# Moving the second attention of an eight-stage transformer kernel wholly into one interleaved list

### What does this kernel compute?

```
# stage 1: the first attention
x = x + tanh(g_xattn[0]) * L0_xattn(layernorm(x), ctx_1024, ...)
# stage 2: 32 experts, every token takes its best two
rw = softmax(x @ router_w.T);  w = top-2 of rw, zero elsewhere
out = sum over e of (x * w[:, e]) @ W[e]
x = x + tanh(g_ffn[0]) * L0_ffn(layernorm(x))
# stage 3: the second attention, B, NQ, NK, D, H = 2, 512, 154, 128, 16
q = (query @ Wq + bq).reshape(b, nq, H, HD).transpose(0, 2, 1, 3)
k = (key @ Wk + bk).reshape(b, nk, H, HD).transpose(0, 2, 1, 3)
v = (value @ Wv + bv).reshape(b, nk, H, HD).transpose(0, 2, 1, 3)
logits = einsum('bhqd,bhkd->bhqk', q, k) * SCALE + attn_bias
logits = where(safe_mask[:, None, None, :], -inf, logits)
out = einsum('bhqk,bhkd->bhqd', softmax(logits, axis=-1), v)
x = x + tanh(g_xattn[1]) * (out.transpose(0, 2, 1, 3).reshape(b, nq, d) @ Wo + bo)
# stage 4: a low-rank feed-forward; then a third attention, an fp8 layer,
# a fourth attention and a second mixture of experts
x = x + tanh(g_ffn[1]) * (gelu(layernorm(x) @ U1 @ V1 + b1) @ U2 @ V2 + b2)
```

### What was edited?

The steps 0 to 25 move from `walk` into the list `MIDDLE`. Between them stand the last eight expert units of q = 3 (13 and 14 both after step 5, 15 after step 6) and nine events: the copy of the mixed experts (`mix 3`), the transposes back (`back 3`), the addition to x (`add 3`), and for q = 5 the statistics, the normalisation, the transposes (`turn 5`), the query product, the split (`split 5`) and the bias row (`row 5`). From step 6 instead of step 8 on, the scores of a unit are issued one step ahead. Within a step the sums, the evacuation and the end of a pair of token tiles come before the transposes; the sums, the turning of sums, the expansion and the evacuation come one step later than before, and the addition to x has an event of its own one step after the product that it reads.

```
@@ -51,6 +51,7 @@
 
 
 BESIDE = 8
+AHEAD = 6
...
@@ -77,29 +78,36 @@
         if lag < k <= 2 * n + lag and k > first:
             yield "collect", *unit(s, k - lag - 1)
 
-        for i in range(k + (s == 2 and k > BESIDE), k + (s == 2 and k >= BESIDE) + 1):
+        for i in range(k + (s == 2 and k > AHEAD), k + (s == 2 and k >= AHEAD) + 1):
             if i < 2 * n:
                 yield "feed", *unit(s, i)
         if k < 2 * n:
             yield "scores", *unit(s, k)
+        pairs = [(2 * s + pair // 2, pair % 2, k - ((pair + 1) * n // 2 - 1)) for pair in range(4)]
+        if s > 0:
+            for q, p, since in pairs:
+                if since == 3:
+                    yield "sums", q, p
+                if since == v_last + 1:
+                    yield "evacuate", q, p
+                if since == end:
+                    yield "finish", q, p
+                if since == end + 1:
+                    yield "add", q, p
         if s == 0 and 2 <= k < 2 * n + 2:
             yield "normalise", *unit(s, k - 2)
         if lag <= k < 2 * n + lag:
             yield "transpose", *unit(s, k - lag)
-        for pair in range(4):
-            since = k - ((pair + 1) * n // 2 - 1)
-            q, p = 2 * s + pair // 2, pair % 2
-            if s > 0 and since == 2:
-                yield "sums", q, p
-            if s > 0 and since == 4:
+        for q, p, since in pairs:
+            if s > 0 and since == 5:
                 yield "turn sums", q, p
-            if s > 0 and since == 6:
+            if s > 0 and since == 7:
                 yield "expand", q, p
             if v_first <= since <= v_last:
                 yield "values", q, (p, since - v_first)
-            if since == v_last:
+            if s == 0 and since == v_last:
                 yield "evacuate", q, p
-            if since == end:
+            if s == 0 and since == end:
                 yield "finish", q, p
     if last > first and lag < last <= 2 * n + lag:
         yield "collect", *unit(s, last - lag - 1)
@@ -120,11 +128,6 @@
 
 
 def head_steps(q):
-    if q == 4:
-        for k in range(BESIDE):
-            yield from steps(2, k, k + 1)
-            yield "expert", 3, 16 - BESIDE + k
-        return
     k0 = q % 2 * UNITS[q // 2]
     yield from steps(q // 2, k0, k0 + 2)
 
@@ -132,7 +135,7 @@
 def rest_steps(q, part):
     s, n = q // 2, UNITS[q // 2]
     if q % 2 == 0:
-        cuts = (2, 4, 6, n) if s == 0 else (BESIDE, BESIDE + 1, BESIDE + 2, n)
+        cuts = (2, 4, 6, n)
     else:
         first = tail_end(s)
         cuts = (first, first + 2, first + 4, second_tail(s))
@@ -173,9 +176,13 @@
 
 
 MIDDLE = """
-    stats 6, step 26, norm 6, step 27, turn 6, step 28, step 29, step 30, step 31,
+    step 0, expert 8, step 1, expert 9, step 2, expert 10, step 3, expert 11, step 4, expert 12,
+    step 5, expert 13, expert 14, step 6, expert 15, step 7, mix 3, step 8, back 3, step 9, add 3, stats 5, step 10,
+    norm 5, turn 5, step 11, project 5, step 12, split 5, step 13, row 5, step 14, step 15, step 16, step 17,
+    step 18, step 19, step 20, step 21, step 22, step 23, step 24, step 25,
+    step 26, stats 6, step 27, norm 6, turn 6, step 28, step 29, step 30, step 31,
     head 6, gelu 6, step 32, step 33, step 34, q1 6, step 35, scale 8, step 36, tail 6, step 37, stats 8, step 38,
-    step 39, norm 8, step 40, turn 8, step 41,
+    step 39, norm 8, step 40, turn 8, step 41, step 42,
     stats 7, head 8, norm 7, turn 7, project 8, head 7, gelu 7, exps 8, q1 7, probs 8, tail 7,
     stats 9, share 8, tail 8, norm 9, turn 9, stats 10, head 9, norm 10, top 10, turn 10, project 9, exps 9, bias 10,
     probs 9, share 9, tail 9, stats 11, norm 11, turn 11, scale 10, tail 10, stats 12, norm 12, turn 12, scale 11, bias 11,
@@ -191,8 +198,8 @@
         yield what, int(n)
 
 
-LN_AT = {q: q for q in range(6)}
-LN_AT.update({q: 6 + i for i, q in enumerate([n for what, n in middle_steps() if what == "norm"] + [13, 14, 15])})
+LN_AT = {q: q for q in range(5)}
+LN_AT.update({q: 5 + i for i, q in enumerate([n for what, n in middle_steps() if what == "norm"] + [13, 14, 15])})
 LN_ORDER = sorted(LN_AT, key=LN_AT.get)
 
 
@@ -287,10 +294,8 @@
 
     turn(0)
     project(0)
-    for q in (*range(5), 12):
+    for q in (*range(4), 12):
         if q == 12:
-            head(5)
-            tail(4)
             middle()
         head(q)
         if 0 < q < 12:
...
@@ -1357,20 +1355,23 @@
                 wait_t_read(pe, ("amax_t", q))
                 end_t(mm(bank[:, 0:1], ones[0:1, :], am2[0:1, i:i + 1], start=True, stop=True), key)
 
+            def turn_back(q):
+                key = ("fin", q)
+                bank = begin_t(key)
+                pe.wait_ge(o_free, O_USE[q, 0] + 1)
+                for tt in range(TILES):
+                    last = nc.tensor.transpose(bank[:, 128 * tt:128 * tt + 128], o_mixed[:, 128 * tt:128 * tt + 128],
+                                               ident)
+                end_t(last, key)
+
             def tail(q):
                 b, k = q % 2, kind(q)
                 if k == "attn":
                     run_steps(tail_steps(q))
                 elif k == "moe0":
-                    for n in range(13, 16) if q == 2 else ():
+                    for n in range(13, 16):
                         expert_unit(q, n)
-                    key = ("fin", q)
-                    bank = begin_t(key)
-                    pe.wait_ge(o_free, O_USE[q, 0] + 1)
-                    for tt in range(TILES):
-                        last = nc.tensor.transpose(bank[:, 128 * tt:128 * tt + 128], o_mixed[:, 128 * tt:128 * tt + 128],
-                                                   ident)
-                    end_t(last, key)
+                    turn_back(q)
                 elif k == "lowrank":
                     wait_t_read(pe, ("q1", q))
                     tokens_major(("fin", q), lambda tt: q1[:, 128 * tt:128 * tt + 128], v2b[:, :])
@@ -1396,8 +1397,14 @@
                         run_steps(steps(2, n, n + 1))
                     elif what == "turn":
                         turn(n)
-                    elif what == "project" and n == 12:
+                    elif what == "project" and n in (5, 12):
                         project(n)
+                    elif what == "expert":
+                        expert_unit(3, n)
+                        if n + LEAD < 16:
+                            spread(3, n + LEAD)
+                    elif what == "back":
+                        turn_back(n)
                     elif what == "head":
                         head(n)
                     elif what == "q1":
...
@@ -1617,7 +1622,7 @@
                         scale_values(q, n)
                     elif what == "collect":
                         copy_turned(nc.vector, copy, q, n)
-                    elif what == "finish":
+                    elif what == "add" or what == "finish" and layer(q) == 0:
                         t0 = TILES * (q % 2) + 2 * n
                         add_to_x(q, ("fin", q, n), range(t0, t0 + 2), 256)
 
@@ -1765,6 +1770,27 @@
                 quantise(xnT[i][:, :], fsc[:, 4:5], (fq[:, 0, :], fq[:, 1, :]), x8[:, i, :], quant_ready)
                 dve.wait_ge(quant_ready, i + 2)
 
+            def take_query(q):
+                key = ("q", q)
+                wait_t_full(dve, key)
+                bias = {1: bq1, 3: bq3}[layer(q)]
+                free_t(v.tensor_scalar(qT[:, :], t_bank(key)[:, :], bias, 8.0 ** -0.5, ALU.add, ALU.mult), key)
+
+            def split_query(q):
+                done = split12 if q == 12 else split
+                first = 0 if q == 12 else 3 * STACKS[q]
+                wait_t_read(dve, ("q", q))
+                for saved in parts_saved:
+                    dve.wait_ge(saved, 16 * STACKS[13 if q == 12 else q])
+                if q == 13:
+                    wait_s_full(dve, "qs", 3)
+                v.tensor_copy(parts[:, 0, :], qT[:, :]).then_inc(done, 1)
+                dve.wait_ge(done, first + 1)
+                link(v.tensor_tensor(left[:, :], qT[:, :], parts[:, 0, :], ALU.subtract))
+                v.tensor_copy(parts[:, 1, :], left[:, :]).then_inc(done, 1)
+                dve.wait_ge(done, first + 2)
+                v.tensor_tensor(parts[:, 2, :], left[:, :], parts[:, 1, :], ALU.subtract).then_inc(done, 1)
+
             def project(q):
                 k = kind(q)
                 if k == "fp8":
@@ -1774,25 +1800,10 @@
                 if k == "attn2":
                     add_row(q)
                 if k in ("attn", "attn3") and q >= 2:
-                    key = ("q", q)
-                    wait_t_full(dve, key)
-                    bias = {1: bq1, 3: bq3}[layer(q)]
-                    free_t(v.tensor_scalar(qT[:, :], t_bank(key)[:, :], bias, 8.0 ** -0.5, ALU.add, ALU.mult), key)
-                    if q == 12 or q in STACKS:
-                        done = split12 if q == 12 else split
```

(42 more changed lines are left out.)

### What does the profiler show before the change?

One profiled execution on the slowest core, in us unless ns is written; L12 is line 12 of the kernel. 1 busy time (PEld: TensorE's weight loads), 2 busy tenths in 40 slices (PEclk: granted clock), 3 DMA queues, 4 the chain that ended last, 5 costly groups with the idle time before them and its releaser, 6 DMA issues.

```text
span 515.9 us, 5464 instructions
## 1 busy us (share of the span) xinstructions
PE 396.6 (77%) x1726; PEld 211.4 (41%) x1726; DVE 284.1 (55%) x691; ACT 206.0 (40%) x647; POOL 52.9 (10%) x50
## 2 busy tenths in 40 slices
PE   3968888699989985477577877553663988989996
PEld 3657877354434443244344344331221113233332
DVE  2453443744858875756754433637676444476443
ACT  1437661425200484588686124200300348314321
POOL 5023338011000000000000000000000000000000
PEclk9988998799999997686869768555765599989999
DMA  7980000022004051863000003000005000000000
GB/s 259 372 226 0 1 0 2 0 63 55 15 0 92 11 145 53 140 160 98 0 2 1 1 0 118 21 1 25 0 0 104 3 3 4 1 0 1 20 0 22
DMA packets 30692, 26.03 MB, mean 50 GB/s; under 512 B 2177, under 2 KB 29042, under 8 KB 30530
## 3 DMA queue, kind: packets, MB, share of 16 engines
q1 hardware_dynamic: 28904, 24.67, 18.0%
q10 hardware_dynamic: 1760, 1.01, 0.6%
HBM read 23.37 MB, written 2.19 MB: 50 GB/s over the span
## 4 chain that ended last, share of the span: by engine, by line
PE 57%; DVE 17%; ACT 12%; issue 5%; DMA 5%; POOL 2%; SPq 1%; DVEq 0%; ACTq 0%; POOLq 0%
PE psO L1179 9%; ACT probs L2129 6%; PE psS L1207 6%; PE psT L959 3%; PE psO L976 2%; PE psS L936 2%; DMA parts_scratch<-parts 2%; PE psS L1167 2%; DVE negmax L1586 2%; PE psS L1196 2%; DVE xn L1540 2%; PE psS L1077 2%; ACT pT L2009 2%; PE psO L1228 2%; PE psT L1305 2%
## 5 line engine op out<-in xcount | busy, mean ns | idle before, releaser
L2129 ACT ACTIVATE probs<-scores_sb,negmax 128x154 f32<-128x154 f32 x136 | 62.0, 565 | 42.3 <-DVE negmax L1586 42.3
L1179 PE MATMUL psO<-pT,experts 128*128 128x512 f32 x128 | 62.0, 610 | 0.0
L2381 POOL TENSOR_TENSOR rstd<-vareps,expo 128x4 f32<-128x4 f32 x16 | 16.1, 1008 | 360.5 <-DVE vareps L1532 360.5
L1736 DVE TENSOR_TENSOR pT<-psS,xnT 128x1024 f32<-128x1024 f32 x32 | 38.7, 1223 | 22.3 <-PE psS L1167 19.1
L959 PE MATMUL psT<-const,probs 128*128 128x128 f32 x192 | 37.5, 328 | 7.2 <-ACT pT L2009 5.6
L1629 DVE TENSOR_REDUCE negmax<-psS 128x4 f32<-128x616 f32 x32 | 24.4, 796 | 20.7 <-PE psS L1077 20.1
L1207 PE MATMUL psS<-xnT,experts 128*128 128x512 f32 x72 | 35.6, 618 | 0.0
L2009 ACT ACTIVATE xnT<-psT 128x512 f32<-128x512 f32 x16 | 9.6, 603 | 63.9 <-PE psT L1305 63.9
L959 PEld LDWEIGHTS psT<-const,probs 128*128 128x128 f32 x192 | 30.4, 212 | 11.5 <-ACT pT L2009 9.2
L2129 ACT ACTIVATE probs<-psS,negmax 128x154 f32<-128x154 f32 x64 | 26.8, 552 | 16.5 <-DVE negmax L1586 16.5
L1179 PEld LDWEIGHTS psO<-pT,experts 128*128 128x128 f32 x128 | 23.5, 195 | 20.3 <-issue 18.6
(11 more groups left out here) (275 smaller groups left out, 702.3 us busy)
## 6 DMA issues: line engine op xcount, KB each, us to landing
bias<-in_fside SPq DMA_DIRECT2D x8, 1232.0 KB, 7.0
early<-parts_scratch SPq DMA_DIRECT2D x21, 128.0 KB, 4.1
experts<-in_w_exp SPq DMA_DIRECT2D x1, 2048.0 KB, 11.6
parts_scratch<-parts SPq DMA_DIRECT2D x9, 128.0 KB, 1.7
sq<-in_sq SPq DMA_DIRECT2D x1, 704.0 KB, 12.8
phi<-in_phi SPq DMA_DIRECT2D x1, 616.0 KB, 11.2
experts<-in_w1T SPq DMA_DIRECT2D x1, 576.0 KB, 3.9
experts<-in_w3T SPq DMA_DIRECT2D x1, 576.0 KB, 4.9
```

Source lines behind the costliest of these rows:

```text
L1179: last = mm(psO[:, :], w_exp0[:, e, :], weighed[n % 4][:, i, :], start=e == 0, stop=e == E0 - 1)
L1736: v.tensor_tensor(weighed[n % 4], src, xnT[q % 2][:, :].unsqueeze(1).broadcast_to([128, 2, HT]), ALU.mult).then_inc(s_free[S_USE[q, n][0]], 1)
L2129: last = a(probs[:, ring, :, g], src[:, g, 0:SK], ACT.Exp, bias=negmax[:, ring, g:g + 1], accum_out=totals[:, g:g + 1])
```

### How long did it take before?

| what | value |
|---|---|
| time, median of 3 executions | 514.87 us (511.91 to 518.09) |
| profiled execution, its own time | 517.89 us |
| span of the profiled execution | 515.9 us |
| mean granted TensorE clock, share of full | 0.842 |
| busy: TensorE (PE), VectorE (DVE), ScalarE (ACT), GpSimd (POOL) | 396.6, 284.1, 206.0, 52.9 us |
| ACT busy in the 10 us from 200 and from 270 us | 5.08 and 8.85 us |
| PE busy and granted clock in the 10 us from 210 us | 6.30 us, 0.50 |
| PE busy and granted clock in the 10 us from 240 us | 8.73 us, 0.97 |

### What happened to the run time?

New time over old: 0.9732, so faster.

The changed kernel takes 502.53 us (501.08 to 503.45), against 516.41 us for the kernel before on the same chip: a ratio of 0.9732, 95% interval 0.9691 to 0.9773. It is 2.7% faster. The profiled execution took 503.45 us with a span of 501.5 us.

What follows compares the result with a forecast made beforehand. The prediction held that where the change acts no engine is full and the order of the list binds. Its terms, 8 + 3 - 1.5 = 9.5 us won, gave 505.4 us, between 499.5 and 511.5.

Steps and rivals of the forecast that it cites:

- 8 us up to unit 16: Up to unit 16: interleaving takes away VectorE's queue waiting, so the unit stands at about 218.5 instead of 226.69, 8 us won.
- The waiting of about 12 us: Units 7 to 10: their bias sums lie 21.1 us apart, about 12 us of it waiting that interleaving can take away.
- the stack ready by 218: Before unit 16: last reads of the stack end at 215.3; contention or later splitting may make that 218.
- 3 us behind unit 16: Behind unit 16: the separate addition to x takes away two waits of about 2 us, counted as 3 us in all.
- the later evacuation: End of each pair: it delays this and, with a later split, the 8 us are given back, 517 us; no own chance.
- 1.5 us for later hand-over and lower clock: Last steps and denser work: hand-over one step later and part of the work at a lower clock, 1.5 us lost.

### Why the prediction came true in its number and was wrong in its cause

**The main cause.** The gain of 2.7% (502.53 us against 516.41, ratio 0.9732, 0.9691 to 0.9773) comes mainly from the order of the events within a step, not from interleaving the query chain. With only the old order within a step put back the kernel took 512.82 us, so that 10.3 of the 13.9 us were lost. With only the list put back, the whole expert tail and query chain in one block again, it took 502.38 us (0.9667 to 0.9849). Against the kernel before, that kernel changes the order and the early scores alone, and its trace shows where these win: 3.0 us up to unit 16 and 7.5 us from there to unit 31 (53.2 and 90.5 us behind unit 0, 56.2 and 101.0 before). Within the order the larger part is that the sums of a pair of token tiles (the softmax sums), their turning (a small transposing product) and their expansion (the product that spreads them) come one step later: with these alone put back it took 509.12 us (6.6 us more). The evacuation (VectorE scales the values out of PSUM), one step later, comes second: put back together with the sums the time was 513.23 us, put back alone 505.67 us, whose interval (0.9712 to 0.9845) overlaps that of the changed kernel. These parts were only undone one by one beside the new list. That the order carries the gain is shown by the times; how it does so is read from single waits.

**How the sums cost time.** The two PSUM banks for transposes are used in turn, and ScalarE empties most of them behind four exponentials each. The turned sums take one more. One step earlier they stand just ahead of the query product and of the transposes for the next stage, and those wait for the bank: 1.7 us at unit 12 and 2.8 us at the transposes, in the trace with the sums put back. VectorE stood 4.8 us for the query product there and 2.3 us in the changed kernel. Unit 16 comes 1.3 us later there and unit 31 5.7 us, so the first wait is worth some 1.3 us and the second is the largest one found of the 4.4 us behind it; the rest was not traced to single waits. Of the two, the kernel before has only the second, with 1.62 us. Its query product did not wait, since it stood far ahead of the first turned sums.

**How the evacuation costs time.** In VectorE's queue it stood ahead of the next unit's bias sum, and it waits for the last value product, which in TensorE's queue stands behind the scores and transposes of the step. When TensorE waits for the stack at unit 16, VectorE stands with it: with the evacuation alone put back TensorE waited 2.58 us for the stack and VectorE 6.10 us in front of the evacuation, and unit 16 came 52.1 us behind unit 0 instead of 49.0. The kernel before has no wait for the stack there, and its evacuations wait only 0.9 to 1.0 us each: this large wait, too, belongs to the old order beside the new list. The Trainium skill says the same of the queues (PSUM — Partial Sum Buffer, section Engine vs sequencer instructions): those of ScalarE, VectorE and GpSimd are strict first in, first out, and matmuls start in program order; the traces agree, with this 6.10 us.

**Step by step.**
- The prediction took 8 us up to unit 16 from VectorE no longer waiting in its own queue behind the experts, the normalisation and the query product. In its start this was right: the waits of 4.30 and 3.49 us became 0.59 and 2.32, and unit 12 stood 8.0 us closer to unit 0. Up to unit 16, 7.2 us were left (56.2 to 49.0 us behind unit 0). But this is the step that failed, because the gain was put on the list: with the old order in the steps the list and the early scores win 1.8 us at unit 16 (54.4) and 3.1 us at the query product of q = 12 (the fourth attention), and with the new order the list's removal costs 4.2 us at unit 16 and 0.9 us at that product (178.5 against 177.6). The waiting of about 12 us that the prediction read from the trace was worth 0.9 us at that point.
- The lead meets the stack. The split stood at 207.0 before and at 208.1 after, and TensorE now stands 2.80 us for the stack in front of the scores of unit 16, which it did not before: the stack, not the units ahead of it, sets unit 16. With the split moved directly behind the query product the kernel took 497.97 us. With the split there and the list in one block it took 502.38 us, so the list is worth some 4 us once the split is not held back. The intervals overlap (0.9572 to 0.9740 and 0.9667 to 0.9849), so this is likely and not shown.
- It had the stack ready by 218 from a row that ends at 215.3. That row shows the issue of the reads, not their landing: in the changed kernel the issue ended at 216.25 and the data was there at 219.60. Unit 16 stood at 220.4 instead of 218.5.
- It took 3 us behind unit 16 from the separate addition to x. Units 16 to 31 went from 44.8 to 39.0 us, 5.8 us, and not by the addition: with the product and the addition put back the time was 503.62 us and this stretch 39.8 us, though waits of 0.90 and 1.25 us were back in front of the additions. The sums, which carry most of that part (put back alone, 43.4 us), were in the diff and not in the sum, and the later evacuation was named only as something that could cost time. The granted clock of the stretch was 0.73 before and 0.82 after; what part of the 5.8 us is the clock was not separated.
- It took off 1.5 us for later hand-over and lower clock. From unit 31 to the query product of q = 12 nothing changed (89.9 and 89.6 us), and the profiled execution won some 2 us behind it, where the granted clock was 0.95 before and 1.00 after in the 27 us around the second mixture of experts. Such differences of the clock are also found between kernels that take the same time (0.92 and 1.00 behind unit 31, with and without the list), so they are not put down to the change.
- The number, 505.4 us, was 2.9 us from the measured 502.5, and that is partly luck. The sum was 8 + 3 - 1.5 = 9.5 us, where 13.9 were won; 1.5 us of this miss do not show, since the sum started from 514.87 us and the kernel before took 516.41 in the comparison. The 8 us came out near the 7.2 at unit 16, but these took both parts (1.8 us with the old order, 3.0 us with the old list), and behind unit 16 a net 1.5 us was forecast where 6.1 were won up to q = 12.

Open is why the removal of the list costs only 0.9 us at q = 12 in detail: the wait for the stack and the clock of the stretch behind unit 31 (21.9 us at 0.92 against 20.4 us at 1.00) are in the traces, but each kernel was profiled once. Open is also which waits of the kernel before make up the 7.5 us that the order wins between units 16 and 31.

### What carries over to other kernels?

A large wait in an in-order queue is not yet a gain: ask what the next thing is that can't come earlier (here data that goes through DRAM), and price the wait against that. In an interleaved list a small event that takes a shared PSUM bank, or that waits for the end of another engine's step, can belong behind the next unit's work; the new places of such events decided 10 of 14 us here. And when a change has parts that can be undone one by one, undo each, since the most visible wait was not the main cause three times here. A wait found in such a kernel need not have stood in the kernel before: look there too.

### What did the runs show of the hardware?

- A DMA queue's row ends with the issue: the last reads of the stack were issued by 216.25 us and landed at 219.60. The DMA engines were busy for 95% of the ten us from 210; whether that made the landing later was not tested.
- The granted clock changes what the same work costs. From 210 to 220 us, with 2.80 us of waiting for the stack and 6.35 us of busy time, TensorE's granted clock was 0.52 in the mean, close to the lower level (1.2 GHz), and it rose to 1.00 only at about 224 us, behind unit 16: about 105 matmuls took 16.95 us of busy time at a mean of 0.74 and 12.15 us at 1.00 (2.4 GHz) in the kernel that had no such wait. That the wait held the clock down is not shown: the kernel before, without it, has 0.50 in the same ten us. By the Trainium skill (TensorE: Matmul & The Clock Gate, section What's actually happening) a gate passes either half or all of the 2.4 GHz clock's pulses, by how busy TensorE has been; the traces agree, with stretches at 0.50 and 1.00.
